# Both halves of the tokens in one pass of the MLP chunks: 512-column first products

## The diff under test

The chunks of a stage become jobs. The first 6, 5 and 5 chunks (SSM, FF, FFN) are computed for half 0 alone; the remaining 2, 3 and 11 for both halves in one job, whose twelve first products have 512 columns, whose gelus and subtraction have 512 columns, and whose second products are twenty-four; then the first chunks are computed for half 1 alone. FFN is no longer done in two turns. The ring slot of a weight and the place of `h` are now taken from tables of the last user. The gelu result that feeds the subtraction stands in the upper half of the bank for a single job, and over the product itself for a double one. Chunk 0 of SSM for half 0 is computed plainly: unsplit float32 weights out of the staging place, unsplit tokens, 4 first products and 2 second ones; its split form is made later, for half 1. Staging grows from 5 to 7 places of its own, the DMA scratch of the program is set to 1024, the steps of every engine are ordered anew, and the start has more `warm` steps (57 instead of 35) and has `quarter:0` ahead of `turn:0`.

```diff
-STAGING = 5
-CHUNKS = 64
-H_RING = 3
+STAGING = 7
+SOLO = 6, 5, 5
+H_PLACES = 6
 SCORE_PARTS = 2
 XHATS = 2
-SPLIT = 2
+PLAIN = 1
...
+JOBS = []
+for _stage, _count, _solo in ((SSM, 8, SOLO[0]), (FF, 8, SOLO[1]), (FFN, 16, SOLO[2])):
+    JOBS += ([(_stage, c, (0,)) for c in range(_solo)] + [(_stage, c, (0, 1)) for c in range(_solo, _count)]
+             + [(_stage, c, (1,)) for c in range(_solo)])
...
+def weight_slots():
+
+    last_user = {FIRST_SLOT[stage] + c: (2 * (stage == FFN), g) for g, (stage, c, _) in enumerate(JOBS)}
+    last_user.update({i: (1, i) for i in range(FIRST_SLOT[ATT], FIRST_SLOT[FFN])})
+    slot_of, before, last = {}, {}, {}
+    for i in range(SLOTS):
+        free = [p for p in range(RING_SLOTS) if p not in last]
+        place = free[0] if free else min(range(RING_SLOTS), key=lambda p: last_user[last[p]])
+        if place in last:
+            before[i] = last[place]
+        slot_of[i], last[place] = place, i
+    return slot_of, before, last_user
...
+def h_places():
+
+    at, used, place_of, before = 0, {}, {}, {}
+    for g in range(PLAIN, len(JOBS)):
+        width = len(JOBS[g][2])
+        if at + width > H_PLACES:
+            at = 0
+        places = range(at, at + width)
+        users = [used[p] for p in places if p in used]
+        if users:
+            before[g] = max(users)
+        place_of[g] = at
+        used.update({p: g for p in places})
+        at = (at + width) % H_PLACES
+    return place_of, before
...
 PE_STEPS = """
-warm:0 warm:1 warm:2 warm:3 warm:4 warm:5 warm:6 warm:7 turn:0@0 quarter:0 warm:8 warm:9 warm:10 warm:11 quarter_turn:0 warm:12 warm:13 quarter:1
-warm:14 warm:15 warm:16 warm:17 quarter_turn:1 quarter:2 turn:1@1 warm:18 warm:19 quarter_turn:2 warm:20 quarter:3 warm:21 warm:22 warm:23 warm:24
-warm:25 warm:26 quarter_turn:3 m1_block:0@2 m1_block:1 m1_block:2 warm:27 warm:28 warm:29 warm:30 m1_block:3 m1_start:0 m1_start:1@3 m1:0 m1:1 m1:2@0
-warm:31 warm:32 warm:33 warm:34 m2_start:0 m1:3@1 m2:0 m2_start:1 m2:1 m2_start:2 m2:2 m2_start:3 m2:3 m1:4@2 m1:5@3 m1:6@0 turn:2@1 m2_start:4 m2:4
-m1:7@2 turn:3@3 m2_start:5 ada:8@0 m2:5 m2_start:6 m2:6 m2_start:7 gate:0@1 gate:1 m2:7 ada:9 ada:10 ada:11 m1_start:8@2 m1:8 m1:9@3 m2_start:8 m2:8
-m2_start:9 m2:9 ada_turn:2@1 m1:10@0 m1:11@2 m2_start:10 m2:10 m2_start:11 m1:12@3 m1:13@1 gate:2@0 m1:14@2 m1:15@3 gate:3 m2:11 m2_start:12 m2:12
...
+warm:0 warm:1 warm:2 warm:3 warm:4 warm:5 warm:6 warm:7 warm:8 warm:9 warm:10 warm:11 warm:12 warm:13 warm:14 warm:15 warm:16 warm:17 warm:18 warm:19
+quarter:0 turn:0@0 quarter_turn:0 warm:900 warm:901 warm:902 warm:903 warm:904 warm:905 quarter:1 warm:20 warm:21 warm:22 warm:23 warm:24 warm:25
+warm:26 warm:27 quarter_turn:1 warm:906 warm:907 warm:908 warm:909 quarter:2 warm:28 warm:29 warm:30 turn:1@1 warm:31 quarter_turn:2 quarter:3 warm:32
+warm:33 warm:34 warm:35 warm:36 warm:37 warm:38 warm:39 quarter_turn:3 m1_block:0@2 m1_block:1 m1_block:2 m1_block:3 warm:40 warm:41 warm:42 warm:43
+warm:44 warm:45 warm:46 m2_start:0 m2:0 m1_start:1@1 m1:1 m1:2@3 m2_start:1 m1:3@2 m2:1 m2_start:2 m2:2 m1:4@3 m2_start:3 m2:3 m2_start:4 m2:4
+turn:2@0 m1:5@1 turn:3@2 ada:8@3 m2_start:5 m2:5 ada:9 ada:10 m1_start:6@1 m1:6 m1:7@2 ada:11 gate:0@1 gate:1 m1:8@3 m1:9@1 m1:10@0 m2_start:6 m2:6
+ada_turn:2@1 m2_start:7 m2:7 m2_start:8 m2:8 m1:11@0 m2_start:9 m2:9 m1:12@2 m2_start:10 m2:10 turn:4@3 m2_start:11 m2:11 m1:13@2 turn:5@0 m2_start:12
+m2:12 m2_start:13 m2:13 m1_start:14@2 m1:14 m1:15@0 gate:2@1 gate:3 m1:16@3 m1:17@1 m2_start:14 m2:14 m1:18@0 m2_start:15 m2:15 turn:6@1 m2_start:16
...
+turn_probs:12 turn_probs:13 turn_probs:14 turn_probs:15 m1:29@0 weigh:3@1 m2_start:27 m2:27 m1:30@2 proj:3@1 m2_start:28 m2:28 m2_start:29 m2:29
+turn:14@1 m1:31@2 turn:15@3 m2_start:30 m2:30 m2_start:31 m2:31 m1_start:32@0 m1:32 m1:33@3 m1:34@2 m2_start:32 m2:32 m2_start:33 m2:33 m2_start:34
+m2:34 m1:35@2 m1:36@1 m2_start:35 m2:35 m1:37@0 m2_start:36 m2:36 m1:38@0 m1:39@1 m2_start:37 m2:37 m1:40@1 m1:41@2 m1:42@1 m1:43@0 m2_start:38 m2:38
+m1:44@3 m2_start:39 m2:39 m1:45@2 m2_start:40 m2:40 m1:46@1 m2_start:41 m2:41 m1:47@0 m2_start:42 m2:42 m2_start:43 m2:43 m2_start:44 m2:44
+m2_start:45 m2:45 m2_start:46 m2:46 m2_start:47 m2:47
 """
 ACT_STEPS = """
-load_silu:0 silu:0 load_gelu:0 normalise:0 first_hi:0 first_mod:0 normalise:1 first_hi:1 first_mod:1 first_hi:2 first_mod:2 hi_a:0 hi_b:0 hi_a:1
-hi_b:1 first_hi:3 first_mod:3 hi:2 hi:3 gelu:0 gelu:1 gelu:2 hi:4 hi:5 gelu:3 hi:6 hi:7 normalise:2 gelu:4 gelu:5 normalise:3 gelu:6 x_hi:2 gelu:7
...
+load_silu:0 silu:0 normalise:0 normalise:1 load_gelu:0 first_mod:0 first_mod:1 first_mod:2 hi:0 first_mod:3 hi:1 gelu:0 first_hi:0 first_hi:1 hi:2
+hi:3 gelu:1 gelu:2 hi:4 gelu:3 hi:5 normalise:2 gelu:4 normalise:3 hi:6 hi:7 gelu:5 modulate:3 gelu:6 gelu:7 hi:8 gelu:8 gelu:9 hi:9 gelu:10 gelu:11
...
+cond:0 stats:0 quarter_rows:0 stats:1 quarter_table:0 quarter_rows:1 quarter_table:1 quarter_rows:2 first_mod:0 quarter_table:2 first_mod:1
+quarter_rows:3 first_mod:2 quarter_table:3 first_mod:3 lo:0 lo:1 first_lo:0 first_lo:1 lo:2 lo:3 split_h:1 split_h:2 stats:2 lo:4 split_h:3 stats:3
...
-        h = sb("h", [P, H_RING, 2, HTOK], F32R)
+        h = sb("h", [P, 2, H_PLACES * HTOK], F32R)
...
+        first_x, first_h = kq[:, 0, 0, :, :], kq[:, 0, 1, :, :]
...
+        def activated(g):
+
+            return bank("m1", g)[:, 2 * HTOK - width(g):2 * HTOK]
+
+        def h_part(g, part):
+            return h[:, part, H_PLACE_OF[g] * HTOK:H_PLACE_OF[g] * HTOK + width(g)]
...
             def first_block(k):
 
                 target = take_bank("m1", 0) if k == 0 else bank("m1", 0)
-                pe.wait_ge(first_hi_act, k + 1)
-                pe.wait_ge(first_hi_dve, k + 1)
+                pe.wait_ge(first_mod_act, k + 1)
+                pe.wait_ge(first_mod_dve, k + 1)
                 if k == 0:
-                    pe.wait_ge(*rounded(0, 0))
-                products(target[:, 0:HTOK], [(slot(0, HI)[:, k * P:(k + 1) * P], tokens(0, HI, k))], first=k == 0)
+                    pe.wait_ge(*loaded(STREAM_AT["w", 0]))
+                last = nc.tensor.matmul(target[:, 0:HTOK], staged(STREAM_AT["w", 0])[:, k * P:(k + 1) * P], first_x[:, k, :],
+                                        start=k == 0, stop=k == KC - 1)
+                if k == KC - 1:
+                    last.then_inc(m1_done, 1)
+
+            def plain_product(g):
+
+                target = take_bank("m1", g)
+                pe.wait_ge(*loaded(STREAM_AT["w", g]))
+                products(target[:, 0:HTOK], [(staged(STREAM_AT["w", g])[:, k * P:(k + 1) * P], first_x[:, k, :]) for k in range(KC)],
+                         first=True, last=True).then_inc(m1_done, 1)
+
+            def plain_second(g, tile):
+                return nc.tensor.matmul(wide[:, tile, :], first_h[:, g, tile * P:(tile + 1) * P], staged(STREAM_AT["w", g])[:, D:2 * D],
+                                        start=g == 0, stop=False)
...
+            def all_tokens(g, part, k):
+
+                halves = JOBS[g][2]
+                return xn[:, :, part, k, :] if len(halves) == 2 else tokens(halves[0], part, k)
+
+            def into(g):
+                target = bank("m1", g)[:, 0:width(g)]
+                return target.rearrange("p (h t) -> p h t", t=HTOK) if len(JOBS[g][2]) == 2 else target
+
             def high_products(g):
-                stage, half, c, i = chunk(g)
-                if g > 0:
-                    target = take_bank("m1", g)
-                    if is_first_chunk(g):
-                        wait_for_both(pe, xhi_dve, xhi_act, shared("x_hi", BPC * stage + HALF_TILES * half + 1))
-                    if half == 0:
-                        pe.wait_ge(*rounded(i, 0))
-                    products(target[:, 0:HTOK], [(slot(i, HI)[:, k * P:(k + 1) * P], tokens(half, HI, k)) for k in range(KC)], first=True)
-                if half == 0:
-                    pe.wait_ge(*split_done(i, 0))
-                products(bank("m1", g)[:, 0:HTOK], [(slot(i, LO)[:, k * P:(k + 1) * P], tokens(half, HI, k)) for k in range(KC)])
+                stage, c, halves, i = job(g)
+                take_bank("m1", g)
+                if g == PLAIN:
+                    pe.wait_ge(first_high_done, 2)
+                for half in starting(g):
+                    wait_for_both(pe, xhi_dve, xhi_act, shared("x_hi", BPC * stage + HALF_TILES * half + 1))
+                if 0 in halves or i < PLAIN:
+                    pe.wait_ge(*rounded(i))
+                products(into(g), [(slot(i, HI)[:, k * P:(k + 1) * P], all_tokens(g, HI, k)) for k in range(KC)], first=True)
+                if 0 in halves or i < PLAIN:
+                    pe.wait_ge(*split_done(i))
+                products(into(g), [(slot(i, LO)[:, k * P:(k + 1) * P], all_tokens(g, HI, k)) for k in range(KC)])
...
-            def product(g, tile, a, b):
-                stage, half, c, i = chunk(g)
```

(127 more changed lines are left out.)

179 lines of the change are left out of this document (71 added, 108 removed).

## The program it belongs to

```python
# layer 0
emb = silu(t) @ ada_w + ada_b
norm = where(m, layernorm(x) * (1 + scale) + shift, 0)
ssm = gelu(norm @ ssm_w1 + ssm_b1) @ ssm_w2 + ssm_b2 + gelu(norm @ bwd_w1 + bwd_b1) @ bwd_w2 + bwd_b2
x = x + gate_msa * where(m, ssm, 0)
ff_norm = layernorm(x) * (1 + scale_mlp) + shift_mlp
x = x + gate_mlp * (gelu_tanh(ff_norm @ ff_w1 + ff_b1) @ ff_w2 + ff_b2)
# layer 1
xn = modulate(layernorm(x, ln1_w, ln1_b), shift_a, scale_a)
q, k, v = xn @ wq + bq, xn @ wk + bk, xn @ wv + bv      # 16 heads of 32
x = x + softmax(q k^T / sqrt(32)) v @ wo + bo
xn = modulate(layernorm(x, ln2_w, ln2_b), shift_f, scale_f)
x = x + gelu(xn @ w1 + b1) @ w2 + b2
```

## The kernel as it stood

| | |
|---|---|
| time, median of 3 (lowest to highest) | 293.93 us (293.72 to 294.29) |
| time of the profiled execution | 293.93 us |
| its span, slowest core (all cores) | 292.3 us (287.8 to 292.3) |
| TensorE busy | 278.6 us, 95% |
| its weight loads busy (beside the matmuls) | 241.9 us, 83% |
| ScalarE, VectorE, GpSimd busy | 161.3, 127.7, 128.3 us |
| granted TensorE clock over the span, by slices | 9 tenths or more in all 40 |
| stretch 0 to 20 us: TensorE busy | 12.39 us |
| stretch 155 to 200 us (attention): TensorE busy | 43.43 of 45 us |
| stretch 240 to 285 us (FFN): TensorE busy | 45.00 of 45 us |

### One profiled run, no edit

How to read it: one execution, slowest core, us unless ns; L and a number is a source line. 1 busy time by engine, 2 the same in 40 slices (tenths; PEclk the granted TensorE clock), 3 DMA queues, 4 the chain that set the end, 5 groups by cost and what they waited for, 6 DMA issues and landing times.

```text
span 292.3 us, 6342 instructions; the slowest of 8 cores (287.8 to 292.3 us)
## 1 busy us (share of the span) xinstructions
PE 278.6 (95%) x2073; PEld 241.9 (83%) x2073; DVE 127.7 (44%) x300; ACT 161.3 (55%) x392; POOL 128.3 (44%) x99
## 2 busy tenths in 40 slices
PE   2699999999999999999999999799999999999994
PEld 2469897798777979979999978698879999889983
DVE  1258934355538556178164355663551111211212
ACT  4247755346852635595698979695643274423240
POOL 0208660446835304499748684962260367200000
PEclk9999999999999999999999999999999999999999
DMA  6997593499999205047402240220040200000102
GB/s 159 327 322 234 186 327 137 146 281 313 350 352 323 117 9 210 0 156 252 169 2 61 85 130 18 74 72 3 2 145 3 72 0 2 0 0 3 72 2 72
DMA packets 11040, 37.91 MB, mean 130 GB/s; under 512 B 1248, under 2 KB 1792, under 8 KB 10752
## 3 DMA queue, kind: packets, MB, share of 16 engines
q1 hardware_dynamic: 11008, 37.50, 38.9%
HBM read 36.43 MB, written 1.06 MB: 128 GB/s over the span
## 4 chain that ended last, share of the span: by engine, by line
PE 91%; DVE 3%; issue 2%; DMA 2%; ACT 1%; DVEq 0%; POOL 0%; SPq 0%; ACTq 0%; POOLq 0%
PE banks L448 46%; PE wide L561 30%; PE banks L461 3%; PE banks L523 2%; PE wide L645 2%; PE wide L467 2%; DMA x_tiles<-x_dram 2%; PE banks L656 1%; PE wide L478 1%; PE wide L637 1%; DVE weights L828 1%; PE wide L489 1%; PE banks L510 1%; DVE bn L794 1%; ACT xhat L715 1%
## 5 line engine op out<-in xcount | busy, mean ns | idle before, releaser
L448 PE MATMUL banks<-xn,weights 128*128 128x256 f32 x960 | 123.3, 286 | 0.3 <-issue 0.2
L448 PEld LDWEIGHTS banks<-xn,weights 128*128 128x128 f32 x960 | 119.3, 192 | 4.6 <-issue 3.2
L1019 POOL TENSOR_TENSOR weights<-staging,weights 128x1024 fp32r<-128x1024 f32 (+1 forms) x33 | 76.5, 2337 | 56.1 <-ACT weights L708 48.7
L561 PE MATMUL wide<-weights,h 128*128 128x512 f32 x384 | 94.6, 395 | 0.4 <-DVE h L823 0.4
L561 PEld LDWEIGHTS wide<-weights,h 128*128 128x128 f32 x384 | 69.9, 188 | 16.1 <-issue 2.8
L741 ACT ACTIVATE h<-banks,consts 128x256 fp32r<-128x256 f32 x64 | 30.3, 473 | 69.5 <-PE banks L448 41.1
L823 DVE TENSOR_TENSOR h<-banks,h 128x256 fp32r<-128x256 f32 x64 | 26.7, 422 | 78.5 <-ACT banks L742 78.4
L708 ACT ACTIVATE weights<-staging 128x1024 fp32r<-128x1024 f32 x34 | 35.6, 1071 | 9.5 <-PE wide L561 5.9
L742 ACT ACTIVATE banks<-banks,consts 128x256 f32<-128x256 f32 x64 | 28.3, 442 | 0.0
L1039 POOL TENSOR_TENSOR probs<-probs,inv 128x512 f32<-128x512 f32 x16 | 16.5, 1040 | 16.0 <-DVE inv L983 16.0
L761 ACT ACTIVATE probs<-wide,negmax 128x128 f32<-128x128 f32 x64 | 22.4, 413 | 0.2 <-DVE negmax L973 0.2
(11 more groups left out here) (83 smaller groups left out, 235.4 us busy)
## 6 DMA issues: line engine op xcount, KB each, us to landing
staging<-stream_dram SPq DMA_DIRECT2D x50, 512.0 KB, 7.3
values<-stream_dram SPq DMA_DIRECT2D x10, 512.0 KB, 8.1
x_tiles<-x_dram SPq DMA_DIRECT2D x4, 256.0 KB, 6.9
probs<-gate_rows SPq DMA_DIRECT2D x1, 1024.0 KB, 7.6
probsT<-gate_rows SPq DMA_DIRECT2D x1, 1024.0 KB, 13.2
bias_rows<-rows_att_dram SPq DMA_DIRECT2D x1, 768.0 KB, 11.2
out_dram<-x_tiles SPq DMA_DIRECT2D x3, 256.0 KB, 2.1
bias_rows<-rows_ssm_dram SPq DMA_DIRECT2D x1, 512.0 KB, 6.5
```

The costliest lines, as they stand in the source:

```text
L448: done = nc.tensor.matmul(target, lhs, rhs, start=first and s == 0, stop=last and s == len(steps) - 1)
L561: return nc.tensor.matmul(wide[:, HALF_TILES * half + tile, :], h[:, g % H_RING, a, tile * P:(tile + 1) * P], slot(i, b)[:, D:2 * D], star ...
L1019: nc.gpsimd.tensor_tensor(slot(i, LO)[:, columns], staged(STREAM_AT["w", i])[:, columns], f32(slot(i, HI)[:, columns]), ALU.subtract).then ...
```

## Forecast, written ahead of the run

TensorE was taken to bound the kernel nearly everywhere, busy 278.6 of 292.3 us. Width, start, plain chunk 0 and the give-back summed as -2.1 - 1.5 - 1.2 + 0.8 = -4.0 us, so 289.9 us, range 287.0 to 292.8.

## Timing with the edit

Faster: a run takes 3.0% less time than it did.

The changed kernel takes 284.32 us (median of 4 executions, 283.82 to 287.05) against 293.83 us for the kernel before in the same comparison: ratio 0.9695, 95% interval 0.9631 to 0.976, so 9.5 us faster. Forecast were 289.9 us with a range of 287.0 to 292.8: right in direction, but outside the range.

What follows compares the result with a forecast made beforehand.

Steps and rivals of the forecast that it cites:

- Step 1: In the chunks computed for both halves, merging 192 pairs of 256-column first products into 512-column ones saves 2.1 us.
- Step 2: At the start, putting the first modulation quarter ahead of the first normalised tile saves 1.5 us, despite added warming transposes.
- Step 3: Behind the modulation, computing chunk 0 plainly wins back two thirds of 1.7 us of split waits and warming: 1.2 us.
- Step 4: Fewer chunks hiding half 1's normalisation in the last MLP, and reordered attention joints, cost 0.8 us.
- The strongest way to slower: Warming transposes and full-precision chunk 0 use up the start's gain; half 1 late 1.0 us at three points: 294.8 us; slower 0.10.

## Looking back

### Why the prediction was right in direction and wrong in size

The kernel was forecast at 289.9 us and takes 284.3, from 293.8.

**The main cause.** The gain has two halves of about the same size. On the median core the modulation table, which everything waits for, is complete 4.5 us sooner (22.8 to 18.3 us), and the stretch from there to the last matrix product, the body, in which TensorE hardly ever stands, is 5.3 us shorter (265.1 to 259.8 us, within 0.3 us on every core; on one core of eight the table came at 21.7 us). The sooner table is mostly TensorE's clock, which the added warming transposes raised early: in the old kernel, on six of eight cores, a quarter of the table took 1.08 us and its transposes 0.85 until the first chunk began at 21 to 23 us, in the new one, on most cores, 0.64 and 0.58 from about 8 us on. In a run where the clock fell again on one core, the granted clock there was 0.50 (1.2 GHz) where the quarter took 1.08 us, and 1.00 (2.4 GHz) on a core with the short durations. Two cores of the old kernel whose first quarter began at the same moment (8.86 and 8.82 us) had the table at 18.8 us, with short quarters from the second on, and at 21.6 us, with long ones. TensorE's new list up to the table, put alone into the old kernel, brought the median core from 291.2 to 287.8 us, and the time to 290.0 us in the one execution in which no core was slowed or late, 3.4 us below before on that chip: three quarters of the start's 4.5 without any of the rest. Of the body's 5.3 us, 2.6 are the 512-column products, by a run of their own; about 1.1 behind the table and 1.0 at the attention's end are read from the traces. The Trainium skill, TensorE: Matmul & The Clock Gate, Part 1, says that half rate is the default state of the array and that activity releases it. The traces agree in this: every core of both kernels begins with transposes 0.21 us apart, and they come to 0.12 us or less after TensorE has worked.

**Step 1, the width: right.** Merging 192 pairs of 256-column products was priced at 0.011 us each, 2.1 us. Products of 512 columns took 0.228 us where a pair took 0.240. With the double jobs put back to 256 columns and all else kept, the body was 262.4 to 262.8 us instead of 259.8: 2.6 us, 0.5 more than forecast. The Trainium skill, TensorE: Matmul & The Clock Gate, Back-to-back issue gap, gives 262 and 518 cycles for 256 and 512 columns, which at 2.4 GHz is an estimate of 0.109 and 0.216 us: two narrow ones are hardly dearer than a wide one by it. The traces agree in that, with 0.240 for two and 0.228 for one, and are some five to ten per cent above its figures.

**Step 2, the start: the step that failed.** It was treated as a matter of waiting and order (the first quarter ahead of the first tile: 1.5 us), the added warming transposes as a cost, and the clock at the start was put at nothing; measured were 4.5 us. Order alone, the first quarter put ahead of the first tile in the old kernel, was worth 1.1 us on the median core, and in time nothing that could be told from zero (ratio 0.9985, 0.9959 to 1.0011). Order with twelve more transposes was worth 4.2 us on the median core, so 3.0 for the transposes, and 1.9 us in time. Twelve transposes taken out of the new kernel cost 2.0 us, although its first quarter began a microsecond sooner. The evidence was in the trace of the kernel before: on core 2 its warming transposes stood 0.22 us apart at 21 us (six in 22.49 - 21.15 us), and the four at 29 us 0.09 apart (29.62 - 29.27 us), and I read the former as spaced by waits. The two levels were there to be seen, and that core's whole start up to 25 us ran at the lower one, though TensorE was busy in nearly every moment from 10 us on. What is left of the 4.5 us is not the clock alone: the old kernel with the new list still waited 0.9 us for VectorE ahead of the last transposes of the table, and the changed kernel does not.

**Step 3, chunk 0 computed plainly: about right, but not run by itself.** It was expected to give back 1.2 us of waits for the splits. From the table to the end of the fourth chunk's second products the old kernel took 37.46 - 23.34 = 14.1 us, the new one 31.94 - 17.45 = 14.5 us, but by then it had done one more chunk's first products (28.95 to 30.39, 1.4 us): 1.1 us gained. The plain chunk costs TensorE more time than the split one (17.38 to 19.22 and 20.10 to 21.49, 3.2 us, against 12 x 0.120 + 6 x 0.227 = 2.8); it pays because nothing is waited for. The clock is no part of the 1.1 us, although five of the old kernel's first products behind 24.69 us were still at half rate: with the clock up before the table, in the old kernel with the new list, that stretch took 14.4 us and not less than 14.1, since TensorE then waited 1.42 us instead of 0.43 for VectorE's subtraction; the two cores of the kernel before whose clock was up by 13 us took 14.4 to 14.5 us for it, with waits of 1.40 and 1.42. Against the run with the new list the gain is 1.4 us. The change in TensorE's order came with the plain chunk, and the two were not separated.

**Step 4, 0.8 us given back at the joints: wrong in sign.** It was feared that half 1 of the tokens, normalised behind five chunks of the last MLP's half 0 instead of eight, would come late. Five were enough: TensorE had no wait in the last MLP, and at the attention's end TensorE's waits fell from 1.51 to 0.46 us. That is 1.0 us gained where 0.8 was to be lost. It comes with the reordered lists; it was not isolated. No other wait of TensorE above 0.2 us stands in either trace behind the first four chunks.

**The sum.** 4.5 + 2.6 + 1.1 + 1.0 = 9.2 us, of the 9.8 that the two halves make on core medians and the 9.5 in time; the rest was not traced to a place. Only the first two terms rest on runs of their own. The predicted 4.0 fell short by 3.0 in the start and 1.8 at the joints; the range of 287.0 to 292.8 left no room for a term three times as large.

**The strongest way to slower did not come.** Full precision and extra transposes were to use up the gain of the start, and half 1 was to be late where both halves meet. The transposes gave the larger part of that gain, and no such wait is in the trace.

**What stays open.** Which core is late, and when. In each kernel with the new start, now and then one core's table comes 2 to 6 us late, at half clock. The late cores looked at had waited 0.7 to 2.4 us at a place among the quarters, most of them for the first weights of the table. Both with a wait above 2 us were late, but the shorter waits do not decide it: two cores of the changed kernel waited 0.80 us each for those weights, and one had the table at 18.1 us and the other at 21.7; in other kernels of this start, cores with waits of 0.9 to 1.3 us kept the short durations. The changed kernel had 1 late core in 32 in its first comparison and 2 in 22 in the second. Without ten of the transposes between the quarters it had 8 in 32 on one chip and 3 in 34 on another, so whether those ten matter is not settled.

### What to carry to other kernels

Before pricing a start-up of short dependent steps, look at what one kind of TensorE instruction takes there and later in the same trace: if the same transpose is 0.21 us early and 0.11 late, the start up to there runs at half clock, and filling its idle time with harmless matmuls may be worth more than a better order (3.0 against 1.1 us on the median core here). Where TensorE is the bound, widening 256-column matmuls to 512 was worth some five per cent of their own time here (0.228 us for 0.240). When the time is that of the slowest of eight cores, split each trace at a point that all cores must pass: here the body of each of the two kernels agreed to 0.3 us on all cores and gave the small terms cleanly, while all scatter sat in the 20-odd us before.

### What the runs showed of the hardware

- The granted-clock column can say 1.00 where the array is at half rate. Core 2 of the kernel before has 1.00 in the stretch from 10 to 15 us (the row below), with quarters of 1.08 us; in a run where the clock fell after it had risen, the same durations stand beside 0.50. Durations of equal instructions are the surer sign.

```profile
10.00:15.00 5.00, 5.00 (x30) 2.69 (x30) 1.71 (x6) 1.10 (x3) 0.81 (x2) 1.00 0.97 311
```

- What this core did before its clock rose: 4.33 us idle until 9.55 us, then busy in nearly every moment with the tile's transposes, quarters and warming transposes; the rise lies among the 33 products that begin at 24.69 us, whose first five stand about 0.21 us apart and the rest 0.12.
- The low clock also lengthens work that seems too small to matter: transposes of a quarter, with 4 columns each, took 0.85 instead of 0.58 us, and the step from one quarter to the next was 2.9 to 3.5 us on core 2 of the kernel before and 2.0 to 2.6 on that of the changed one, with more warming transposes between them.
